# A transformer MLP with a low-rank rotation behind it: fp32 products turned into split products of three passes

## The edit

The rotation takes `residT` as a high and a low half, one chunk of 128 features in each of the steps 1 to 5, with `URI` split too and high and low side by side in the weights (columns 0 to 63 and 64 to 127), so that `side` holds two partial sums in its two halves of the partitions. The back projection runs as three passes for each chunk, in steps 7 to 11, with `UT` stacked twice along the contraction. The low half of the last 64 features is no longer folded: ScalarE scales it by the gate into partitions 64 to 127 of the last chunk, it goes through rotation and transposes as it is, and VectorE adds it at the end. `residT` has one buffer instead of two, loaded in step 13, and the input of the next block is loaded in step 4 instead of 13. Before the first stage three small transfers inside SBUF duplicate the tail of `URI` and the rows of `UT`.

```diff
-    ROT_AT, ADD_AT, OUT_AT = 1, 3, 9
+    ROT_AT, ADD_AT, OUT_AT, LOAD_X_AT, LOAD_RES_AT = 1, 7, 12, 4, 13
...
-        fold = sb("fold", [P, RD])
-        tail_sum = sb("tail_sum", [P, BLK])
...
-        x3 = sb("residT", [P, 2, KC, BLK])
+        x3 = sb("residT", [P, KC, BLK])
...
-        wT = sb("rotT", [P, BLK])
-        up = sb("UT_rows", [P, KC * P])
-        uri = sb("URI_cur", [P, KC, RD])
+        x3h = sb("resid_hi", [P, 2, BLK], F32R)
+        x3l = sb("resid_lo", [P, 2, BLK], F32R)
+        wTh, wTl = sb("rotT_hi", [P, BLK], F32R), sb("rotT_lo", [P, BLK], F32R)
+        uph, upl = sb("UT_hi", [P, KC * P], F32R), sb("UT_lo", [P, KC * P], F32R)
+        uri = sb("URI_cur", [P, KC, 2 * RD], F32R)
...
-                    if f == OUT_AT + KC - 1 and nxt:
-
-                        if prev:
-                            s.wait(sp, "o_ready", n * KC)
-                        s.wait(sp, "x2_in", n * 32 + 32)
+                    if f == LOAD_X_AT and nxt:
                         s.wait(sp, "h_done", n * FT + 1)
                         load_block(n + 1)
-                        load_residual(n + 1)
+                    if f == LOAD_RES_AT and prev:
+                        s.wait(sp, "o_ready", n * KC)
+                        load_residual(n)
...
-            with pool.Fori(0, NBLK) as n:
-
-                s.wait(pool, "w_done", n)
-                pool.tensor_copy(gate[:, 0:full], modv[:, bass.ds(n // BPB, 1), GATE_F, 0:full].rearrange("p a c -> p (a c)"))
-                pool.tensor_copy(gate[0:tail, full:KC], modv[0:tail, bass.ds(n // BPB, 1), GATE_F, full:KC].rearrange("p a c -> p (a c)"))
-                pool.tensor_copy(uri[:, :, :], URI[:, bass.ds(n // BPB, 1), :, :].rearrange("p a c d -> p (a c) d")
-                                 ).then_inc(s["cur_ready"], 1)
+            s.wait(pool, "b1_in", 64)
+            for n in range(NBLK):
+                b = n // BPB
+                s.wait(pool, "w_done", n * KC)
+                pool.tensor_copy(gate[:, :], modv[:, b, GATE_F, :])
+                pool.tensor_copy(uri[:, :, 0:RD], URI[:, b, :, :]).then_inc(s["uri_hi"], 1)
+                s.wait(pool, "uri_hi", n + 1)
+                pool.tensor_tensor(uri[:, :, RD:2 * RD], URI[:, b, :, :], uri[:, :, 0:RD].bitcast(F32), ALU.subtract).then_inc(s["cur_ready"], 1)
...
-                if f == ROT_AT:
-                    s.wait(act, "w_done", r + 1)
-                    act.activation(wT[0:RD, :], side[0:RD, :], ACT.Copy).then_inc(s["wT_ready"], 1)
+                if f == ROT_AT + full:
+                    s.wait(act, "w_done", r * KC + KC)
+                    act.activation(wTh[:, :], side[:, :], ACT.Copy).then_inc(s["wT_ready"], 1)
...
-                if f == OUT_AT + full:
-                    s.wait(act, "t_done", r * KC + KC)
-                    act.activation(xo[:, :, full * P:D], side[:, :].rearrange("p (t c) -> p t c", t=TPB)[:, :, 0:tail], ACT.Copy
-                                   ).then_inc(s["xo_ready"], 1)
+
+            def low_tail(r):
+
+                s.wait(act, "cur_ready", r + 1)
+                s.wait(act, "y_done", r * FT + FT)
+                act.activation(x3[tail:P, full, :], acc[tail:P, full, :], ACT.Copy, scale=gate[tail:P, full:KC]
+                               ).then_inc(s["tail_ready"], 1)
...
-                if f == 0:
-
-                    s.wait(pe, "xo_ready", r * KC)
-                    s.wait(pe, "copy_ready", r + 1)
-                    pe.matmul(side[0:tail, :], fold[:, :], tail_sum[:, :], start=True, stop=True).then_inc(s["fold_done"], 1)
-                if f == ROT_AT:
-
-                    s.wait(pe, "cur_ready", r + 1)
-                    s.wait(pe, "x3_ready", r * KC + KC)
-                    for c in range(KC):
-                        last = pe.matmul(side[0:RD, :], uri[:, c, :], slot(x3, r, c, P), start=(c == 0), stop=(c == KC - 1))
+                if ROT_AT <= f < ROT_AT + KC:
+
+                    c = f - ROT_AT
+                    if c == 0:
+                        s.wait(pe, "xo_ready", r * KC)
+                        s.wait(pe, "cur_ready", r + 1)
+                    s.wait(pe, "rot_lo", r * KC + c + 1)
+                    passes = ((2 * RD, x3h), (RD, x3l))
+                    for m, x in passes if c < full else passes[::-1]:
+                        last = pe.matmul(side[0:m, :], uri[:, c, 0:m], x[:, c % 2, :], start=(c == 0 and m > RD),
+                                         stop=(c == full and m > RD))
                     last.then_inc(s["w_done"], 1)
                 if ADD_AT <= f < ADD_AT + KC:
 
                     c = f - ADD_AT
                     if c == 0:
-                        s.wait(pe, "wT_ready", r + 1)
+                        s.wait(pe, "wl_ready", r + 1)
                     else:
                         s.wait(pe, "o_ready", r * KC + c)
-                    pe.matmul(side[:, :], up[:, c * P:(c + 1) * P], wT[:, :], start=True, stop=True).then_inc(s["r_done"], 1)
+                    cols = slice(c * P, (c + 1) * P)
+                    pe.matmul(side[:, :], uph[:, cols], wTh[:, :], start=True, stop=False)
+                    pe.matmul(side[:, :], upl[:, cols], wTh[:, :], start=False, stop=False)
+                    pe.matmul(side[:, :], uph[:, cols], wTl[:, :], start=False, stop=True).then_inc(s["r_done"], 1)
...
-                            s.wait(pe, "x3_ready", n * KC - 1)
+                            s.wait(pe, "x3_ready", n * KC)
+                            s.wait(pe, "tail_ready", n)
                         rear(n - 1, f)
...
-                for c in range(full):
-                    x = slot(x3, n, c, P)
-                    dve.scalar_tensor_tensor(out=x, in0=acc[:, c, :], scalar=gate[:, c:c + 1], in1=x,
+                for c in range(KC):
+                    x = x3[0:rows(c), c, :]
+                    dve.scalar_tensor_tensor(out=x, in0=acc[0:rows(c), c, :], scalar=gate[0:rows(c), c:c + 1], in1=x,
                                              op0=ALU.mult, op1=ALU.add).then_inc(s["x3_ready"], 1)
-                dve.tensor_copy(tail_sum[:, :], acc[:, full, :]).then_inc(s["copy_ready"], 1)
 
             def rear(r, f):
 
-                if f == 0:
-                    s.wait(dve, "fold_done", r + 1)
-                    x = slot(x3, r, full, tail)
-                    dve.scalar_tensor_tensor(out=x, in0=side[0:tail, :], scalar=gate[0:tail, full:KC], in1=x,
-                                             op0=ALU.mult, op1=ALU.add).then_inc(s["x3_ready"], 1)
+                if ROT_AT <= f < ROT_AT + KC:
+                    c = f - ROT_AT
+                    if c >= 2:
+                        s.wait(dve, "w_done", r * KC + c - 1)
+                    if c == 0:
+                        s.wait(dve, "x3_ready", r * KC + KC)
+                    if c == full:
+                        s.wait(dve, "tail_ready", r + 1)
+                    dve.tensor_copy(x3h[:, c % 2, :], x3[:, c, :]).then_inc(s["rot_hi"], 1)
+                    s.wait(dve, "rot_hi", r * (KC + 1) + c + 1)
+                    dve.tensor_tensor(x3l[:, c % 2, :], x3[:, c, :], x3h[:, c % 2, :].bitcast(F32), ALU.subtract
+                                      ).then_inc(s["rot_lo"], 1)
+                if f == ADD_AT - 1:
+                    s.wait(dve, "wT_ready", r + 1)
+                    dve.tensor_tensor(wTl[:, :], side[:, :], wTh[:, :].bitcast(F32), ALU.subtract).then_inc(s["wl_ready"], 1)
                 if ADD_AT <= f < ADD_AT + KC:
                     c = f - ADD_AT
-                    k = rows(c)
                     s.wait(dve, "r_done", r * KC + c + 1)
-                    dve.tensor_tensor(oT[0:k, c, :], side[0:k, :], slot(x3, r, c, k), ALU.add).then_inc(s["o_ready"], 1)
+                    dve.tensor_tensor(oT[:, c, :], side[:, :], x3[:, c, :], ALU.add).then_inc(s["o_ready"], 1)
+                if f == OUT_AT + full:
+
+                    s.wait(dve, "t_done", r * KC + KC)
+                    st_out.wait(dve, "out_st", 16 * r)
+                    both = side[:, :].rearrange("p (t c) -> p t c", t=TPB)
+                    dve.tensor_copy(xo[:, :, full * P:D], both[:, :, 0:tail]).then_inc(s["rot_hi"], 1)
+                    s.wait(dve, "rot_hi", r * (KC + 1) + KC + 1)
+                    dve.tensor_tensor(xo[:, :, full * P:D], both[:, :, tail:P], xo[:, :, full * P:D], ALU.add).then_inc(s["xo_ready"], 1)
```

More of the change, by code:

```diff
@@ L1516, in mlp @@
         side = psum("side_ps", [P, BLK])
-        names = ("copy_ready fold_done b1_in x_in x2_in h_done g_ready hh_ready hs_ready y_done x3_ready cur_ready w_done wT_ready "
-                 "r_done o_ready t_done xo_ready pads_ready")
+        names = ("tail_ready b1_in x_in x2_in h_done g_ready hh_ready hs_ready y_done x3_ready uri_hi cur_ready rot_hi rot_lo "
+                 "w_done wT_ready wl_ready r_done o_ready t_done xo_ready pads_ready")
         s = Counts(sem, names.split(), ("g_ready", "hs_ready", "y_done", "w_done", "xo_ready"))
@@ L1521, in mlp @@
```

(34 more changed lines are left out.)

## The program it belongs to

```python
h = _modulate(_ln(x), shift_f, scale_f)
h = gelu(h @ w_fc1 + b_fc1) @ w_fc2 + b_fc2      # 576 -> 2304 -> 576
x = x + gate_f[:, None, :] * h
...
U, _ = qr(P)                                     # 576 x 64
R = _rotation(cond, W, b)                        # expm of a skew 64 x 64 matrix
z = x @ U
x_rot = x + (z @ R - z) @ U.T
```

## The kernel as it stood

| what | value |
|---|---|
| median of 3 runs | 4106.55 us (4099.13 to 4106.96) |
| profiled execution's own time | 4097.5 us |
| its span | 4095.8 us |
| TensorE matmul busy | 3900.0 us (95%) |
| VectorE busy | 2090.4 us (51%) |
| ScalarE busy | 1344.0 us (33%) |

### One profiled run, no edit

How to read it: one execution, slowest core, us unless ns; L and a number is a source line. 1 busy time by engine, 2 the same in 40 slices (tenths; PEclk the granted TensorE clock), 3 DMA queues, 4 the chain that set the end, 5 groups by cost and what they waited for, 6 DMA issues and landing times. The chain is left out here.

```text
span 4095.8 us, 45423 instructions
## 1 busy us (share of the span) xinstructions
PE 3900.0 (95%) x16606; PEld 2410.6 (59%) x16606; DVE 2090.4 (51%) x4276; ACT 1344.0 (33%) x1588; POOL 108.9 (3%) x114
## 2 busy tenths in 40 slices
PE   5899989999999999999999999987969999999998
PEld 2677755444445444454444445436758777777775
DVE  4444457676666667666666767614542122221221
ACT  0111103444444444444444444443421111111111
POOL 0000000000000000000000000000000000000000
PEclk8899978999999999999999999998979999999999
DMA  5233330121202121121112120106654334443342
GB/s 165 84 115 115 105 116 18 46 63 43 63 21 63 45 61 34 50 60 46 43 41 63 43 63 21 46 21 235 223 203 143 119 93 133 129 131 119 92 133 71
DMA packets 237229, 356.29 MB, mean 87 GB/s; under 512 B 117747, under 2 KB 127987, under 8 KB 223382
## 3 DMA queue, kind: packets, MB, share of 16 engines
q1 hardware_dynamic: 236814, 354.24, 28.8%
q10 hardware_dynamic: 264, 0.05, 0.0%
HBM read 243.50 MB, written 109.89 MB: 86 GB/s over the span
## 5 line engine op out<-in xcount | busy, mean ns | idle before, releaser
L1085 DVE TENSOR_REDUCE max_parts<-shared 128x1 f32<-128x512 f32 x2048 | 1311.1, 686 | 605.8 <-PE shared L960 600.8
L893 ACT ACTIVATE probs<-scoresT 128x1024 f32<-128x1024 f32 x1024 | 981.9, 1023 | 931.5 <-PE scoresT L939 931.5
L952 PE MATMUL av<-probs,v_stat 128*64 128x512 f32 x4096 | 949.3, 600 | 0.0
L960 PE MATMUL shared<-k_stack,q_stack 108*128 108x512 f32 x2048 | 783.7, 436 | 2.4 <-DVE basis_step L1073 1.9
L939 PE MATMUL scoresT<-q_stack,k_stack 110*128 110x512 f32 x2048 | 680.7, 414 | 8.3 <-ACT probs L893 8.3
L960 PEld LDWEIGHTS shared<-k_stack,q_stack 108*128 108x128 f32 x2048 | 392.9, 192 | 405.5 <-issue 248.3
L952 PEld LDWEIGHTS av<-probs,v_stat 128*64 128x64 f32 x4096 | 265.8, 136 | 468.5 <-issue 421.2
L939 PEld LDWEIGHTS scoresT<-q_stack,k_stack 110*128 110x128 f32 x2048 | 359.4, 190 | 189.3 <-ACT probs L893 132.5
L1760 DVE CAST hid_hi<-hid 128x512 fp32r<-128x512 f32 x144 | 61.5, 427 | 792.8 <-ACT hid L1612 792.8
L1727 PE MATMUL acc<-hid_hi,w_ring 128*128 128x512 f32 x1296 | 432.9, 405 | 0.3
L1612 ACT ACTIVATE hid<-hid_ps,b_fc 128x512 f32<-128x512 f32 x144 | 99.2, 689 | 855.8 <-PE hid_ps L1664 855.8
(11 more groups left out here) (247 smaller groups left out, 2720.5 us busy)
## 6 DMA issues: line engine op xcount, KB each, us to landing
w_ring<-w_hi_scratch SPq DMA_DIRECT2D x144, 288.0 KB, 2.6
w_ring<-w_lo_scratch SPq DMA_DIRECT2D x144, 256.0 KB, 3.2
q_stack<-q_hi_scratch SPq DMA_DIRECT2D x64, 288.0 KB
k_stack<-k_hi_scratch SPq DMA_DIRECT2D x64, 288.0 KB
x_blk<-in_x SPq DMA_DIRECT2D x9, 1152.0 KB, 6.9
w_part<-in_L_cond_w_fc SPq DMA_DIRECT2D x32, 324.0 KB, 4.0
w_hi_scratch<-w_part_hi SPq DMA_DIRECT2D x32, 324.0 KB, 4.8
w_lo_scratch<-w_part_lo SPq DMA_DIRECT2D x32, 324.0 KB, 4.8
```

The lines of the kernel that those rows point to most:

```text
L893: act.activation(pr[i % RING][:, :], sc[i % 2][:, :], ACT.Exp, scale=SCALE).then_inc(exp_done, 1)
L952: last = pe.matmul(av[x * VW:(x + 1) * VW, :], vst[n % 2][:, m, :], pr[i % RING][:, x * 512:(x + 1) * 512], start=(m == 0), stop=(m == KT ...
L960: pe.matmul(bk[:, :], q[u][0:STK, qt * P:(qt + 1) * P], k[u][0:STK, kc * MAXW:(kc + 1) * MAXW], start=True, stop=True).then_inc(use_done, 1)
L1085: dve.tensor_reduce(mxp[:, qt, kc:kc + 1], bk[:, :], op=ALU.max, axis=AX.X).then_inc(use_free, 1)
```

## Measured

Change in run time: +3.0%.

The changed kernel took 4220.9 us, median of four executions (4216.34 to 4232.55), and the kernel before 4102.84 us beside it (4096.7 to 4106.96). The ratio is 1.0297, 95% interval [1.0283, 1.0311]. On the 4106.55 us that the prediction started from, that ratio is 4228 us, just above its range.

What follows compares the result with a forecast made beforehand. TensorE bounds the overlapped MLP stages: 16.5 us of waits less 4.0 us of cheaper passes gives +12.5 us, over seven stages +87 us; end -2 and start +2 us; 4106.5 + 87 = 4193 us, range 4165 to 4222.

Steps and rivals of the forecast that it cites:

- The wait for the chunk that VectorE splits: Steps 1 to 5 of each overlapped stage: TensorE waits about 3.3 us for the rotation chunk's halves, 16.5 us a stage.
- The gain in passes: TensorE's cheaper split passes in rotation and back projection, and no fold: 4.0 us saved a block.
- The fold: TensorE's fold of the low half in each block: it goes, saving 0.9 us.
- a lower clock: TensorE's granted clock: could add time, given no size; 0.84 where TensorE was busy 24.55 of 41.80 us.
- The last block, which nothing overlaps: End of the kernel: loses the fold and fp32 passes but gains splits, about -2 us.
- The later start: Start behind new small transfers and the split of the back projection's weights: about +2 us.

## Review

### Why the prediction was right in its direction and cause, and short in its size

**The main cause.** The changed kernel is slower because TensorE waits five times in each of seven stages for a chunk that VectorE splits behind the hidden chunk, which itself waits for GELU on TensorE's latest matmuls. With the two VectorE instructions put ahead of that split, and nothing else changed, the kernel took 4079.85 us beside 4098.44 us of the kernel before, where the change as made took 4220.9 us beside 4102.84 us. The Trainium skill, in "TensorE: Matmul & The Clock Gate", section "Architectural detail: the array is 16× 32×32, not 1× 128×128", calls the queues of ScalarE and VectorE strictly first in, first out. The trace agrees: all 35 times the residual's cast, whose input had been ready since the start of the stage, ran right behind the subtraction of the hidden tile.

**The wait for the chunk that VectorE splits, predicted at 3.3 us a step and 16.5 us a stage: right in its cause and, in sum, in its size.** With 13 unused passes of TensorE in each wait, so that its clock stayed at 1.00, the seven overlapped stages of the changed kernel took 984.7 us, where they took 866.4 us with VectorE's split put first: 118.3 us, 16.9 us a stage. With the same wait and the same unused passes added to the kernel before, its stages took 1003.97 us in place of 888.23 us: 115.7 us, 16.5 us a stage. The 3.3 us a step are made up otherwise than predicted, though: the prediction had them all as idle time, and measured were 3.0 us of it and another 0.3 us because the rotation's two passes take 0.73 us right behind a wait and 0.46 us without one. That the sum agrees this well is in part luck.

**The gain in passes, predicted at 4.0 us a block (rotation 2.1, back projection 0.9, fold 0.9 us): 3.1 us.** With VectorE's split put first, and so the wait out of the way, the seven stages lasted 866.4 us against 888.23 us before, 3.1 us a stage. That is the rotation's 4.43 - 5 x 0.46 = 2.1 us and the back projection's 5 x (0.89 - 0.69) = 1.0 us. The fold brought next to nothing: at the start of a stage TensorE needs the ring's new weights as well, whose transfers are issued only when the last product of the stage before has ended, and they land no earlier without the fold. From the end of that product to the first product of the new stage there were 3172.45 - 3167.70 = 4.75 us before and 3175.86 - 3171.31 = 4.55 us after. Over all seven such places it was no shorter in the run with VectorE's split put first than before (0.1 us longer in the mean). The chains of waits show what ended it, the fold's matmul (`side_ps`) before and a transfer of weights after:

```profile
3164.50 3.20 PE acc L1727 x14
...
3171.38 1.04 PE side_ps L1673 x2
3172.42 0.02 issue
3172.45 0.73 PE acc L1727 x2
```
```profile
3168.11 3.20 PE acc L1741 x14
...
3172.16 3.65 DMA w_ring<-w_lo_scratch
3175.81 0.04 issue
3175.86 3.48 PE acc L1741 x14
```

**The step that failed: the sum left out the clock.** The prediction named a lower clock as something that "could add", and put zero for it. With the waits filled by unused passes, the granted clock in the seven stages was 1.00 in place of 0.97, and they took 984.7 us in place of 1005.46 us: 20.8 us, 3.0 us a stage, were the price of matmuls at 1.2 GHz behind a wait. It is the largest part of what the sum was short by. The row that the prediction quoted for this, a clock of 0.84 in the end that nothing overlaps, showed that TensorE's clock falls when it is idle in pieces; the stages after the change are idle for 116.3 of 1005.46 us, in pieces of 3 us.

**The last block, which nothing overlaps, predicted 2 us shorter: 3.5 us longer.** From the end of the last product of hidden features to the end of the span it took 38.58 us against 35.12 us. The rotation got shorter: from the first four residual chunks to its end 4073.74 - 4063.53 = 10.2 us before, and 4192.18 - 4184.83 = 7.4 us after from all five. But its passes now come in short pieces with idle time between them, and everything behind it ran at the lower clock, as these windows show (kernel before first, its back projection and then its transposes; after in the same order):

```profile
4073.74:4083.90 10.16, 5.63 (x10) 1.49 (x10) 3.45 (x5) 0.59 (x1) 0.00 (x0) 1.00 0.00 0
4083.90:4095.80 11.90, 3.74 (x20) 2.39 (x20) 0.00 (x0) 2.77 (x5) 0.00 (x0) 0.73 0.26 99
```
```profile
4192.20:4205.70 13.50, 8.24 (x15) 4.16 (x15) 4.15 (x6) 0.60 (x1) 0.00 (x0) 0.50 0.00 0
4205.70:4219.90 14.20, 5.58 (x20) 3.58 (x20) 0.85 (x2) 2.39 (x4) 0.00 (x0) 0.50 0.22 83
```

A clock of 0.50 is 1.2 GHz throughout. Not all of the loss is clock: about 0.8 us is VectorE's new subtraction ahead of the back projection (0.70 us and its hand-over) and about 0.5 us the addition of the low half at the very end (two VectorE instructions of 0.43 and 0.42 us where ScalarE had one of 0.38 us). That the rest is the lower clock is read from the windows and not shown by a run, as none kept TensorE busy there.

**The later start, predicted at 2 us: 3.4 us, of which about 2.6 us are the change.** The small transfers and the split of the back projection's weights are waited for before the first matmul of the MLP, which began at 3050.28 us in place of 3047.05 us. But a part of this lies ahead of anything that the change touches: the last transfer of the first block's input was issued at 3037.77 us in place of 3037.12 us, and in the kernel before with the wait added it was issued only at 3044.11 us. From that issue to the first matmul it took 12.5 us after and 9.9 us before.

**The sum.** For seven stages 118.3 - 21.8 + 20.8 = 117.3 us, at the end 3.5 us, at the start 3.4 us: 124.2 us, where the spans differ by 124.1 us. The prediction had 115.5 - 28 + 0 = 87.5 us for the stages, and -2 and +2 us for the end and the start. Of the 37 us between, 21 us are the clock in the stages, 6 us the fold, 5.5 us the end, 3 us the wait and 1.4 us the start.

### What to carry to other kernels

When an operand of the bounding engine is prepared by an engine that works in order, look at what stands ahead of the preparation in that engine's program, and whether this waits in turn for the bounding engine's latest result. If it does, the bounding engine waits once round the loop each time, however free the other engine is (VectorE was busy for 51% of the span); putting the preparation first cost nothing here. Price a new wait of TensorE at its length plus the clock that it loses behind it: here 18% more on waits with short passes around them (20.8 us on 118.3 us), and 53% more (61.6 us on 115.7 us) where the fp32 rotation and back projection stood behind them.

### What the runs showed of the hardware

Waits of about 3 us, with some 7 us of matmuls between them, took TensorE's clock down to 1.2 GHz for a few microseconds in some of the steps and not in others (mean granted clock of the stages 0.97, and 1.00 once the waits were filled). In the changed kernel's second overlapped stage the 14 passes of a product behind the rotation took 4.47 and 5.43 us in two of the five steps, where they take 3.2 us at full clock:

```profile
3329.64 4.47 PE acc L1741 x14
...
3341.07 3.23 PE acc L1741 x14
...
3371.91 5.43 PE acc L1741 x14
```

The Trainium skill, in "TensorE: Matmul & The Clock Gate", section "HAM oscillation — how this bites in real kernels", describes matmul bursts with DMA waits between them, each of which starts at the lower clock. The trace agrees in part: here the waits were for VectorE, and in the seven stages it was some bursts and not all, with a mean clock of 0.97; the same waits in the kernel before, in front of fp32 matmuls, gave 0.93. 455 more matmuls for TensorE, which nobody uses, made the changed kernel 21 us faster and the kernel before with the wait added 55 us.

At the lower clock a pass of 512 columns advanced in 0.43 us, at the full clock in 0.23 us (chain of waits of the kernel after, one pass at the end and one in a stage):

```profile
4112.03 0.23 PE side_ps L1700
...
4194.37 0.43 PE side_ps L1700
```
